# Attention kernel: stack rows laid out anew, division moved to GpSimd, gate softmax for four groups at once

## The diff under test

Three things. The columns of the q and k projections are permuted on the host, so that the two heads of a pair lie 64 partitions apart; the DRAM scratch holds the three stack pieces next to each other, written by three DMAs for each of two column halves (before, one DMA wrote the two distinct parts), and eight DMAs of 48 partitions (before, twelve of 16) load each half of the stacks. The division of the outputs is done by GpSimd, with four buffers where there were two. The gate's logits are copied out by ScalarE, and the softmax is taken on 16 sequences at once, in every fourth round.

```diff
+        write_v = {n: dram.rearrange("g c e n d j t -> g c n e (d j) t") for n, dram in (("q", q_dram), ("k", k_dram))}
+        read_v = {n: dram.rearrange("g c e n d j t -> g c e (n d) j t") for n, dram in (("q", q_dram), ("k", k_dram))}
...
-                for e in range(2):
-                    for n in range(3):
-                        rows = slice(e * 64 + n * DH, e * 64 + (n + 1) * DH)
-                        sp.dma_start(raw(qs[half][rows]).rearrange("d c j t -> d (c j) t"), heads_v["q"][g % 2, STACK["q"][n], e][:, :, t]).then_inc(spread[half], 16)
-                        sp.dma_start(raw(kb[half][rows, :, :, e, :]).rearrange("d c j t -> d (c j) t"), heads_v["k"][g % 2, STACK["k"][n], e][:, :, t]
-                                     ).then_inc(spread[half], 16)
+                for ch in range(DC):
+                    for e in range(2):
+                        rows = slice(e * 64, e * 64 + 3 * DH)
+                        sp.dma_start(raw(qs[half][rows, ch]), read_v["q"][g % 2, ch, e][:, :, t]).then_inc(spread[half], 16)
+                        sp.dma_start(raw(kb[half][rows, ch, :, e, :]), read_v["k"][g % 2, ch, e][:, :, t]).then_inc(spread[half], 16)
...
-                        sp.dma_start(dram[r % 2, :, i].rearrange("x p t -> p x t"), raw(tile[:, i])).then_inc(stored, 16)
+                        for n, x in enumerate(STACK[name]):
+                            sp.dma_start(write_v[name][r % 2, i, n], raw(tile[:, i, x])).then_inc(stored, 16)
...
+            def divide(p):
+                g, b, half = p // 8, p % 8 // 2, p % 2
+                pool.wait_ge(o_read, p + 1)
+                pool.wait_ge(rinv_ready, p + 1)
+                if p % 8 == 0 and g:
+                    pool.wait_ge(oT_full, g * 2)
+                nc.gpsimd.tensor_tensor(on[:, b, half * P:(half + 1) * P].rearrange("p (h d) -> p h d", d=DH), osum[:, p % 4],
+                                        rinv[:, p % 4, :].unsqueeze(2).to_broadcast([P, 8, DH]), ALU.mult).then_inc(on_ready, 1)
+
             def step(r, s, n):
+                if n % 2 == 0 and 0 <= n - LO < NU:
+                    divide((n - LO) // 2)
                 if s == 2 and 0 <= r < G:
...
-                dve.wait_ge(rinv_ready, p + 1)
-                dve.wait_ge(o_read, p + 1)
-                if p % 8 == 0 and g:
-                    dve.wait_ge(oT_full, g * 2)
-                nc.vector.tensor_tensor(on[:, b, half * P:(half + 1) * P].rearrange("p (h d) -> p h d", d=DH), osum[:, half],
-                                        rinv[:, half, :].unsqueeze(2).to_broadcast([P, 8, DH]), ALU.mult).then_inc(on_ready, 1)
...
+            def softmax(q):
+                chain = Chain(dve, soft_link, q * 4)
+                dve.wait_ge(lg_read, q * 4 + 4)
+                chain.link(nc.vector.tensor_reduce(lmax[:], lg[:], AXX, ALU.max))
+                nc.vector.tensor_tensor(lgx[:], lg[:], lmax[:].unsqueeze(2).to_broadcast([P, 16, E]),
+                                        ALU.subtract).then_inc(lgx_ready, 1)
...
-                if s == 15 and 0 <= r - 3 < G:
-                    softmax_end(r - 3)
+                if s == 14 and r - 3 in (3, 7, 11, 15):
+                    softmax((r - 3) // 4)
+                if s == 15 and r - 3 in (3, 7, 11, 15):
+                    softmax_end((r - 3) // 4)
...
-    q_dram = nc.dram_tensor("q_scratch", [2, 2, DC, P, T], F32, kind="Internal").ap()
-    k_dram = nc.dram_tensor("k_scratch", [2, 2, DC, P, T], F32, kind="Internal").ap()
+    q_dram = nc.dram_tensor("q_scratch", [2, DC, 2, 3, DH, 4, T], F32, kind="Internal").ap()
+    k_dram = nc.dram_tensor("k_scratch", [2, DC, 2, 3, DH, 4, T], F32, kind="Internal").ap()
...
+    by_pair = np.arange(D).reshape(DC, 4, 2, DH).transpose(0, 2, 3, 1).reshape(D)
```

More of the change, by code:

```diff
@@ L182, in attention @@
         pT = r_.sb("pT", [P, 3, 2, HU, S], F16)
-        rinv = r_.sb("rinv", [P, 2, 8], F32)
-        osum = r_.sb("osum", [P, 2, 8, DH], F32)
+        rinv = r_.sb("rinv", [P, 4, 8], F32)
+        osum = r_.sb("osum", [P, 4, 8, DH], F32)
         on = r_.sb("on", [P, GB, D], F32)
@@ L189, in attention @@
         xlnT = r_.sb("xlnT", [P, DC, T], F32)
[L190 to L193, removed]
+        lg = r_.sb("lg", [P, 16, E], F32)
+        lgx = r_.sb("lgx", [P, 16, E], F32)
+        lmax = r_.sb("lmax", [P, 16], F32)
+        lsum = r_.sb("lsum", [P, 16], F32)
         score_ps = [r_.ps(f"score{i}", [P, HU, S], F32) for i in range(2)]
@@ L213, in attention @@
         rinv_ready, o_read, on_ready = r_.sem("rinv_ready"), r_.sem("o_read"), r_.sem("on_ready")
-        oT_full, oT_out, wo_full, x2_ready, xlnT_full, xlnT_out, lg_full, lgx_ready, lg_out, soft_link = (
-            r_.sem(n) for n in ("oT_full", "oT_out", "wo_full", "x2_ready", "xlnT_full", "xlnT_out", "lg_full", "lgx_ready",
+        oT_full, oT_out, wo_full, x2_ready, xlnT_full, xlnT_out, lg_full, lg_read, lgx_ready, lg_out, soft_link = (
+            r_.sem(n) for n in ("oT_full", "oT_out", "wo_full", "x2_ready", "xlnT_full", "xlnT_out", "lg_full", "lg_read", "lgx_ready",
                                 "lg_out", "soft_link"))
@@ L223, in attention @@
         xln_v = xln_dram.rearrange("(g b) p d -> g p b d", b=GB)
-        heads_v = {"q": q_dram.rearrange("g x c (j e d) t -> g x e d (c j) t", e=2, d=DH),
-                   "k": k_dram.rearrange("g x c (j e d) t -> g x e d (c j) t", e=2, d=DH)}
+        write_v = {n: dram.rearrange("g c e n d j t -> g c n e (d j) t") for n, dram in (("q", q_dram), ("k", k_dram))}
+        read_v = {n: dram.rearrange("g c e n d j t -> g c e (n d) j t") for n, dram in (("q", q_dram), ("k", k_dram))}
         STACK = {"q": (0, 1, 0), "k": (0, 0, 1)}
@@ L242, in released @@
         def released(kind, g, i):
-            sem = {"xnT": xnT_out, "k": k_split, "q": q_split, "oT": oT_out, "v": v32_ready, "wo": x2_ready, "lg": lgx_ready,
+            sem = {"xnT": xnT_out, "k": k_split, "q": q_split, "oT": oT_out, "v": v32_ready, "wo": x2_ready, "lg": lg_read,
                    "xlnT": xlnT_out}[kind]
@@ L272, in spread_half @@
             def spread_half(g, half):
-                sp.wait_ge(q_stored, 32 * (g + 1))
-                sp.wait_ge(k_stored, 32 * (g + 1))
+                sp.wait_ge(q_stored, 96 * (g + 1))
+                sp.wait_ge(k_stored, 96 * (g + 1))
                 if g:
@@ L303, in step @@
                     sp.dma_start(x_res[:], x_v[r - 2]).then_inc(xres_loaded, 16)
-                for name, at, dram, tile, split, stored in (("k", 4, k_dram, kx, k_split, k_stored), ("q", 6, q_dram, qx, q_split, q_stored)):
+                for name, at, tile, split, stored in (("k", 4, kx, k_split, k_stored), ("q", 6, qx, q_split, q_stored)):
                     if s in (at, at + 1) and 0 <= r < G:
@@ L308, in step @@
                             for half in range(2):
-                                sp.wait_ge(spread[half], 16 * 12 * (r - 1))
+                                sp.wait_ge(spread[half], 16 * 8 * (r - 1))
                         sp.wait_ge(split, r * 2 + i + 1)
-                        sp.dma_start(dram[r % 2, :, i].rearrange("x p t -> p x t"), raw(tile[:, i])).then_inc(stored, 16)
+                        for n, x in enumerate(STACK[name]):
+                            sp.dma_start(write_v[name][r % 2, i, n], raw(tile[:, i, x])).then_inc(stored, 16)
                 if s == 9 and 0 <= r < G:
@@ L395, in scores @@
                 if u % (U // 2) == 0:
-                    pe.wait_ge(spread[half], 16 * 12 * (g + 1))
+                    pe.wait_ge(spread[half], 16 * 8 * (g + 1))
                 if u >= 2:
@@ L520, in read @@
                     if g:
-                        act.wait_ge(k_stored, 32 * g)
+                        act.wait_ge(k_stored, 96 * g)
                     nc.scalar.activation(kx[:, i, 0, :], ps[:], ACT.Identity, bias=bqk[:, 1, i:i + 1]).then_inc(khi_ready, 1)
@@ L525, in read @@
                     if g:
-                        act.wait_ge(q_stored, 32 * g)
+                        act.wait_ge(q_stored, 96 * g)
                     nc.scalar.activation(qx[:, i, 0, :], ps[:], ACT.Identity, bias=bqk[:, 0, i:i + 1]).then_inc(qhi_ready, 1)
@@ L543, in read @@
                 if kind == "lg":
-                    act.wait_ge(lgx_ready, g + 1)
-                    nc.scalar.activation(lgx[:], lg[:], ACT.Exp).then_inc(lg_out, 1)
+                    act.wait_ge(lg_full, g + 1)
+                    if g % 4 == 0 and g:
+                        act.wait_ge(lgx_ready, g // 4)
+                    nc.scalar.activation(lg[:, g % 4 * GB:(g % 4 + 1) * GB, :].rearrange("p b e -> p (b e)"), ps[:, 0:GB * E],
+                                         ACT.Copy).then_inc(lg_read, 1)
             def step(r, s, n):
@@ L553, in step @@
                     exps(n)
+                if s == 14 and r - 3 in (3, 7, 11, 15):
+                    act.wait_ge(lgx_ready, (r + 1) // 4)
+                    nc.scalar.activation(lgx[:], lgx[:], ACT.Exp).then_inc(lg_out, 1)
```

(26 more changed lines are left out.)

## The program it belongs to

```python
score = jnp.einsum('bqhd,bkhd->bhqk', q, k) / np.sqrt(HEAD)      # 16 heads of 16
score = score + (1.0 - mask[:, None, :, :]) * -1000000000.0
attn = jax.nn.softmax(score, axis=-1)
out = jnp.einsum('bhqk,bkhd->bqhd', attn, v).reshape(B, Sq, D)
return out @ Wo.T + bo
...
x = x + jnp.tanh(g_xattn[0]) * attention(_layernorm(x), ctx, mask, ...)
affinity = jax.nn.softmax(jnp.einsum('bsd,ed->bse', _layernorm(x), gate_w), axis=-1)   # 8 experts
gating, idx = jax.lax.top_k(jnp.transpose(affinity, (0, 2, 1)), k)                     # 32 tokens an expert
x = x + jnp.tanh(g_ffn[0]) * experts(...)
```

## Baseline

| what | value |
|---|---|
| time, median of 3 runs (lowest to highest) | 2048.34 us (2044.5 to 2055.86) |
| the profiled execution: its own time | 2047.52 us |
| its span in the profile | 2045.8 us |
| TensorE matmul (PE) busy in the span | 1808.4 us, 88% |
| VectorE (DVE) busy | 1536.8 us, 75% |
| ScalarE (ACT) busy | 1058.7 us, 52% |
| GpSimd (POOL) busy | 582.9 us, 28% |
| DMA | 326.55 MB, mean 160 GB/s |

### Its profile

The page is one execution under the profiler, slowest core; times in us unless marked ns, Lnnn a source line. Parts: engine busy times, 40 slices in busy tenths (PEclk is TensorE's granted clock), DMA queues, the critical chain, the costliest instruction groups (busy, mean ns, idle before and its releaser), DMA issues.

```text
span 2045.8 us, 36636 instructions
## 1 busy us (share of the span) xinstructions
PE 1808.4 (88%) x11912; PEld 1552.9 (76%) x11912; DVE 1536.8 (75%) x4747; ACT 1058.7 (52%) x2212; POOL 582.9 (28%) x647
## 2 busy tenths in 40 slices
PE   2588888988888885389999999999999999999994
PEld 1477676766676674378888888888888888888884
DVE  2699888898998885467776787776888766777654
ACT  1587777777777772434443445443444433444322
POOL 5344454555444533222120211211121110111000
PEclk9788989898889986689999999999999999999996
DMA  4999999999999972435353545535465443545315
GB/s 125 157 182 180 174 203 165 177 170 174 193 175 174 194 95 92 161 131 173 118 191 104 186 164 184 193 126 173 138 234 190 156 138 118 207 140 195 96 59 180
DMA packets 230124, 326.55 MB, mean 160 GB/s; under 512 B 17840, under 2 KB 182832, under 8 KB 227888
## 3 DMA queue, kind: packets, MB, share of 16 engines
q1 hardware_dynamic: 229936, 324.22, 64.7%
HBM read 231.88 MB, written 92.27 MB: 158 GB/s over the span
## 4 chain that ended last, share of the span: by engine, by line
PE 56%; DMA 1%; SPq 1%; POOL 1%; DVE 1%; ACT 0%; issue 0%; DVEq 0%; ACTq 0%
PE e_y L940 6%; PE e_y L939 6%; PE e_y L938 6%; PE e_g L921 6%; PE e_g L922 6%; PE e_g L923 6%; PE e_u L921 6%; PE e_u L923 6%; PE e_u L922 6%; PE e_beside L958 2%; PE e_beside L980 2%; POOL e_xlo L1113 1%; SPq L861 0%; PE e_beside L965 0%; DMA y<-e_cy 0%
## 5 line engine op out<-in xcount | busy, mean ns | idle before, releaser
L1086 ACT ACTIVATE e_hh<-e_g 128x512 f32<-128x512 f32 x256 | 153.1, 598 | 533.7 <-PE e_g L923 533.7
L501 ACT ACTIVATE a_prob<-a_negs,a_negmax 128x128 f32<-128x128 f32 x1024 | 326.2, 391 | 135.0 <-DVE a_negmax L573 133.2
L1263 DVE TENSOR_TENSOR e_hh<-e_u,e_hh 128x512 f32<-128x512 f32 x256 | 176.8, 691 | 288.3 <-PE e_u L923 287.5
L1107 POOL TENSOR_TENSOR e_xr<-e_xf,e_xr 128x256 fp32r<-128x256 f32 x128 | 108.8, 879 | 645.3 <-ACT e_xr L1009 645.3
L939 PE MATMUL e_y<-e_wlo,e_hhi 128*128 128x256 f32 x1024 | 289.7, 283 | 0.0
L940 PE MATMUL e_y<-e_whi,e_hlo 128*128 128x256 f32 x1024 | 289.5, 283 | 0.0
L938 PE MATMUL e_y<-e_whi,e_hhi 128*128 128x256 f32 x1024 | 288.5, 282 | 0.6 <-DVE e_hlo L1269 0.6
L1177 DVE TENSOR_TENSOR e_wlo<-e_stage,e_whi 128x1024 fp32r<-128x1024 f32 x192 | 242.9, 1266 | 3.6 <-ACT e_whi L1003 3.5
L401 PE MATMUL a_score<-a_kb,a_qs 128*128 128x256 f32 x512 | 163.7, 404 | 91.2 <-DVE a_negmax L573 64.5
L573 DVE CUSTOM_DVE_ANT_0 a_negs<-a_score,a_far 128x128 f32<-128x128 f32 x1024 | 234.1, 284 | 0.6 <-issue 0.5
L1003 ACT ACTIVATE e_whi<-e_stage 128x1024 fp32r<-128x1024 f32 x192 | 202.0, 1053 | 39.1 <-DMA e_stage<-wu 39.1
(11 more groups left out here) (140 smaller groups left out, 3829.0 us busy)
## 6 DMA issues: line engine op xcount, KB each, us to landing
e_stage<-wg SPq DMA_DIRECT2D x64, 512.0 KB, 6.2
e_stage<-wu SPq DMA_DIRECT2D x64, 512.0 KB, 5.2
e_stage<-wd SPq DMA_DIRECT2D x64, 512.0 KB, 5.4
a_qs<-q_scratch SPq DMA_DIRECT2D x192, 128.0 KB, 8.3
a_kb<-k_scratch SPq DMA_DIRECT2D x192, 128.0 KB, 8.9
k_scratch<-a_kx SPq DMA_DIRECT2D x32, 512.0 KB, 10.3
q_scratch<-a_qx SPq DMA_DIRECT2D x32, 512.0 KB, 6.8
rows_in<-e_gx SPq DMA_DIRECT2D x16, 1024.0 KB, 3.8
```

The source lines that it names most:

```text
L501: end = nc.scalar.activation(prob[:, u % 4, h, :], negs[:, u % 2, h, :], ACT.Exp, scale=-1.0, bias=negmax[:, u % 2, h:h + 1])
```

## Expected

VectorE and DMA were taken to bind the attention's 45 us round together, TensorE close behind. Of some 4 us saved a round 2.5 were kept, 16 x 2.5 = 40 us, giving 2008 us, range 1960 to 2060 us.

## Timing with the edit

The edit cost 35.0% of the run time.

The changed kernel takes 2765.49 us (median of four runs, 2757.69 to 2774.35), against 2047.41 us before (now the median of four runs): a ratio of 1.350, interval 1.344 to 1.356. It is slower by 718 us, far outside the forecast range of 1960 to 2060 us, and close to the 2770 us that the prediction gave for its strongest way to slower. Nearly all of it lies in the attention: VectorE's last operation on the scores starts at 1485.9 us, and at 778.4 us before.

A forecast was written before the change was run, and what follows sets the result against it.

The forecast's parts named there:

- strongest way to slower: Attention's new stores: first DRAM dimension 2 leaves two engines, 60 us of stores a round; about 2770 us, chance a third.
- the third stored piece: Attention's stores of q and k grow from 2 to 3 MB, costing 2.5 us a round at 407 GB/s.
- stack loads of 48 partitions: Attention's 3 MB of loads a round, 25 us at 121 GB/s, would take 19 us at an estimated 160 GB/s.
- expected gain of 40 us: Attention: of some 4 us saved a round 2.5 are kept, over 16 rounds, 40 us in all.
- VectorE and DMA bind the round together: Attention's 45 us round: VectorE busy 39.8 us and DMA at share 1.01 both limit it, TensorE close behind.
- VectorE's relief: Attention: VectorE loses the division, 3.4 us a round, and about three quarters of six softmax operations, 0.8 more.
- the new wait: Attention: the mask holds GpSimd until 440.1, ahead of the last division, which TensorE needs from 438.0; eats part of the gain.

## Looking back

### Why the prediction was wrong

**The main cause.** The kernel became 718 us slower because each new store of a q or k piece left for DRAM at 51 GB/s, with a DMA share of 0.13, which is two of the 16 DMA engines, where stores before ran at 407 GB/s on all of them. The DRAM side of the new store is 2 x 64 x 512 (two heads of a pair, 64 rows, 512 columns), against 128 partitions in SBUF. With each store cut into two of 64 x 512, the same bytes to the same addresses, the kernel took 2014.45 us instead of 2765.49. With only q's stores cut, half of the bytes stayed on the slow path and the kernel took 2338.51 us. The rows don't name the engines, but the packets count them: in 20 us with nothing but slow stores there are 500 packets of 2 KB at 84 ns each, two under way nearly all the time. The two runs show that the DRAM side's shape sets the rate. That it is the number 2 in front, and not just any difference of shape between the two sides, is argued from this count of two; no store with 4 or 8 in front was run. The stores of a round are 3 MB, or 60 us; with the loads that must wait for them a round takes 89.6 us instead of 45, and TensorE waits 765.4 us for those loads.

**The step that failed: how the stores were served.** The forecast of 2008 us charged the third stored piece with 2.5 us a round, taking the rate of the old stores, 407 GB/s, for the new ones. The old store had 128 partitions in front on both sides; the rate of a DMA is read from rows of a DMA of the same shape, and there were none for this one. The term was 2.5 us and came to some 55: 3 MB at 51 GB/s are 60 us, against 5 us for the old 2 MB at 407 GB/s. The mechanism was named as the strongest way to slower, with its round (some 90 us forecast, 89.6 measured) and its total (2770 us, 2765.49 measured), but got a chance of one third. That the numbers agree so closely is partly luck: the forecast added 60 us of stores and 30 of the rest, and in the round read here the first load could be issued 67.1 us after the first store, which leaves 22.5 for the rest. Nothing in the trace spoke against this mechanism, and the diff showed the 2 in front; that the old stack loads and stores were all written with 16 or 128 in front was no reason to expect their rate of the new ones. By the Trainium skill's "DMA: Bandwidth & Descriptors", section "Rules for kernel authors", an outermost dimension of c, below 16, confines a DMA to at most c engines; the trace agrees, with 51 GB/s at a share of 0.13.

**The loads: right, a little low.** The estimate for stack loads of 48 partitions was 160 GB/s, against 121 for those of 16. A stretch of 2.9 us with nothing but these loads in the changed kernel moved 173 GB/s at a share of 1.13. By the Trainium skill's "SBUF — State Buffer", section "Door 1: The DMA port swizzle", partitions 0 to 15 reach 4 of 16 ports, for which it gives 104 to 109 GB/s, and partitions 0 to 31 reach 8. The 121 and 173 GB/s here fit in direction, though 121 is above the page's figure; loads to partitions from 0 and from 64 on were in flight together, and no run took the ports apart.

**The rest of the forecast: right in sign and near in size, once the stores are mended.** The expected gain of 40 us was 34 with each store cut in two (2048.92 to 2014.45 us). But its parts were told wrongly. The new layout with cut stores, and the old division and softmax, gave 10 us; division and softmax alone, with the old layout, lost 14. When GpSimd's order was also changed, the mask's operation going behind the round's last division, the same division and softmax gave 30 us (2047.61 to 2017.20), with the DMA traffic untouched (the new order without the division was not run). So the forecast's premise that VectorE and DMA bind the round together does not hold for the kernel before: DMA's share of 1.01 did not keep the round at 45 us. VectorE's relief was what paid, once the new wait was gone, and faster loads paid little without it: 10 us alone, and 25 on top of it (2017.20 to 1992.36). The relief itself was near its forecast: VectorE is busy for 1478.5 us in the changed kernel and for 1536.8 before, 3.6 us a round less, where 4.2 was expected. With the new order and the new layout with cut stores together the kernel took 1992.36 us, 55 us less than before.

**The new wait: seen, but undersized.** The prediction saw that GpSimd would hold the round's last division behind the mask, and trusted faster loads to bring the mask forward. With the old loads the wait cost TensorE 37.6 us in eight rounds, and putting the mask's operation behind that division took the kernel with the division from 2062.75 to 2017.20 us (the edit also moved one layer norm ahead of a division; TensorE's wait for that norm stayed at 30.9 us). With the new layout and cut stores the wait was 7.3 us in eight rounds, so the mask did come forward; its median time from issue to landing was 11.0 us, and 14.1 with the old loads. What the prediction had not seen is that GpSimd's layer norm comes late too: with cut stores TensorE waited 34.1 us for it in that stretch, 11.0 before; both changes of order together then gave 22 us more, 1992.36 us.

### What to carry to other kernels

Read both sides of a changed DMA as the instruction carries them, and look at the first dimension: if no transfer of the trace has that shape, no rate of the trace need apply to it, and a small number in front deserves more than the third that it got here. Where engines wait for DMA and the DMA share is low (0.13 in the slow stretches here), suspect a transfer confined to a few engines; the same bytes as two stores with 64 in front ran at a share of 1.05. Test it by splitting that one transfer. Do not take a round with several busy parties for one that all of them bind: free each alone, without the waits that the edit itself brings, and see what it gives. When an operation moves to an engine with room, the question is what stands ahead of it there in program order, not how busy that engine is.

### What the runs showed of the hardware that was not expected

An engine's rate for 2 KB rows did not depend on how many others worked: a packet took 84 ns (median) with two under way and with 16 or more, and 51 GB/s on two engines is 25.5 GB/s each, 407 on sixteen 25.4.

A slow store held the engine that issues it. One issue of a 256 KB store took 4.97 us in the median in the changed kernel; with each store cut in two, twelve issues of 128 KB took 8.50 us together, 0.7 each. And in the kernel with only q's stores cut, one of the twelve fast stores behind the slow ones took 7.10 us to issue, while their median was 0.60.

Small stores cost less than the wider loads gave: with 24 stores of 128 KB a round, 3 MB, in place of four of 512 KB, 2 MB, the new layout alone still made the kernel faster by 10 us (2048.92 to 2039.39 us). What the stores cost by themselves was not run.

Last, a DMA share of 1.00 did not mean that DMA bound the round: the kernel with the division on GpSimd had that share at 2062.75 us, and a change of GpSimd's order took it to 2017.20 us at a share of 1.06 with the same transfers.
